# Expert products taken in quarters, with the next chunk's up product between the quarters of the down product

### What is the reference?

```python
# layer 0: one expert for a row, at most C rows an expert
hmid = jax.nn.relu(jnp.einsum('ecd,edf->ecf', buf, w1) + b1[:, None, :])
ybuf = jnp.einsum('ecf,efd->ecd', hmid, w2) + b2[:, None, :]
...
# layer 1: two experts for a row, weighted by w_dense
for e in range(E):
    h = jax.nn.gelu(xf @ W1[e] + b1[e], approximate=False)
    out = out + w_dense[:, e:e + 1] * (h @ W2[e] + b2[e])
```

### Which lines change?

TensorE takes a quarter of the up product of chunk n+1 and then the same quarter of the down product of chunk n, in turn. The hidden rows have four PSUM banks, one for each quarter; ScalarE activates them in place, and VectorE splits them from there, so that `hidden` in SBUF is gone. The two down products of a chunk share a bank, with one addition of the bias. The high and the low part of the weights are made in quarters, the two matrices in turn. Split rows and split hidden rows have two slots each; weights and rows are loaded a chunk earlier than before. The lines that are replaced stand in the kernel above.

```diff
+    nt, QF = CH // 128, 2
+    Q = KF // QF
+    PQ = PK // Q
...
+        bias_u = [sb(f"bias_up{h}", [128, KF]) for h in range(2)]
+        bias_y = [sb(f"bias_down{h}", [128, D]) for h in range(2)]
         rows = [sb(f"rows{h}", [128, nt, D]) for h in range(2)]
+        x_hi = [sb(f"x_hi{h}", [128, KD, CH], F32R) for h in range(2)]
+        x_lo = [sb(f"x_lo{h}", [128, KD, CH], F32R) for h in range(2)]
+        h_hi = [sb(f"h_hi{h}", [128, KF, CH], F32R) for h in range(2)]
+        h_lo = [sb(f"h_lo{h}", [128, KF, CH], F32R) for h in range(2)]
...
+        pT, pH, pY = ps("p_T"), [ps(f"p_H{i}") for i in range(Q)], [ps(f"p_Y{i}") for i in range(2)]
...
+        def part(w, p, q):
+            if p == 0:
+                return w.rearrange("p (i f) -> p i f", i=KD)[:, :, q * PQ // KD:(q + 1) * PQ // KD]
+            return w.rearrange("p (i f) -> p i f", i=1)[:, :, q * PQ:(q + 1) * PQ]
...
+                e0, e1, e2 = expert(0), expert(1), expert(2)
                 load_rows(0, 0)
+                load_rows(1, 1)
+                load_bias_u(e0, 0)
+                load_bias_y(e0, 0)
+                load_w(1, e1, 1)
+                load_bias_u(e1, 1)
+                sp.wait_ge(turned, 1)
+                load_rows(2, 0)
+                sp.wait_ge(w_lo[0], Q)
+                load_w(0, e2, 0)
+                with sp.Fori(0, chunks // 2 - 1) as r:
                     for h in range(2):
                         n, other = r * 2 + h, 1 - h
+                        e1, e2, e3 = expert(n + 1), expert(n + 2), expert(n + 3)
+                        sp.wait_ge(turned, n + 2)
+                        load_rows(n + 3, other)
+                        sp.wait_ge(w_lo[1], (n + 1) * Q)
+                        load_w(1, e2, h)
+                        sp.wait_ge(w_lo[0], (n + 2) * Q)
+                        load_w(0, e3, other)
...
+                def high(p, slot, q):
+                    s.activation(part(hi[p][slot][:, :], p, q), part(raw[p][slot], p, q), ACT.Copy).then_inc(w_hi[p], 1)
...
+                def step(n, h, r):
+                    other = 1 - h
+                    first_step, last_step = r is None, isinstance(n, int) and n == chunks - 2
+                    bias_loads = 1 if first_step else r + h + 1
+                    s.wait_ge(bias_u_in[other], bias_loads * 16)
+                    for q in range(Q):
+                        s.wait_ge(up, (n + 1) * Q + q + 1)
+                        for f in range(QF):
+                            cell = pH[q][:, f * CH:(f + 1) * CH]
+                            s.activation(cell, cell, act, bias=bias_u[other][:, QF * q + f:QF * q + f + 1])\
+                                .then_inc(acted, 1)
+                        s.wait_ge(w_in[1][other], bias_loads * 16)
+                        if not first_step:
+                            s.wait_ge(down, n * Q + q + 1)
+                        high(1, other, q)
+                        if not last_step:
+                            s.wait_ge(w_in[0][h], (1 if first_step else r + 2) * 16)
+                            high(0, h, q)
+                s.activation(warm, k.ones[0:P, 0:1], act)
+                s.wait_ge(w_in[0][0], 16)
+                for q in range(Q):
+                    high(0, 0, q)
+                step(-1, 1, None)
+                with s.Fori(0, chunks // 2 - 1) as r:
+                    for h in range(2):
+                        step(r * 2 + h, h, r)
+                        store(r * 2 + h, h)
...
+            @block.gpsimd
+            def _(g):
+                def low(p, slot, m, q):
+                    g.wait_ge(w_hi[p], m * Q + q + 1)
+                    g.tensor_tensor(part(lo[p][slot][:, :], p, q), part(raw[p][slot], p, q),
+                                    part(hi[p][slot][:, :], p, q).bitcast(F32), ALU.subtract).then_inc(w_lo[p], 1)
+                def step(n, h, last):
+                    for q in range(Q):
+                        low(1, 1 - h, n + 1, q)
+                        if not last:
+                            low(0, h, n + 2, q)
+                for q in range(Q):
+                    low(0, 0, 0, q)
+                step(-1, 1, False)
+                with g.Fori(0, chunks // 2 - 1) as r:
+                    for h in range(2):
+                        step(r * 2 + h, h, False)
+                step(chunks - 2, 0, True)
+            @block.vector
+            def _(v):
+                slots_free(v, 2, biased)
+                def split_x(m, slot):
+                    v.wait_ge(turned, m + 1)
+                    both = pT[:, :].rearrange("p (i n) -> p i n", n=CH)
+                    v.tensor_copy(x_hi[slot][:, :, :], both).then_inc(x_high, 1)
+                    v.wait_ge(x_high, m + 1)
+                    v.tensor_tensor(x_lo[slot][:, :, :], both, x_hi[slot][:, :, :].bitcast(F32), ALU.subtract)\
+                        .then_inc(x_split, 1)
+                def split_h(m, slot, q):
+                    fs = slice(QF * q, QF * (q + 1))
+                    held = pH[q][:, :].rearrange("p (f n) -> p f n", n=CH)
+                    v.wait_ge(acted, m * KF + QF * (q + 1))
+                    if not isinstance(m, int) or m > 1:
+                        v.wait_ge(down, (m - 1) * Q + q + 1)
+                    v.tensor_copy(h_hi[slot][:, fs, :], held).then_inc(h_high, 1)
+                    v.wait_ge(h_high, m * Q + q + 1)
+                    v.tensor_tensor(h_lo[slot][:, fs, :], held, h_hi[slot][:, fs, :].bitcast(F32), ALU.subtract)\
+                        .then_inc(h_split, 1)
+                def add_bias(n, h, r):
+                    v.wait_ge(bias_y_in[h], r * 16 + 16)
+                    v.wait_ge(y_out[h], r * 16 + 16)
+                    v.wait_ge(down, Q + n * Q + Q)
+                    v.tensor_tensor(y[h][:, :, :], pY[h][:, :].rearrange("p (t c) -> p t c", t=nt),
+                                    bias_y[h][:, :].unsqueeze(1).broadcast_to([128, nt, D]), ALU.add).then_inc(biased, 1)
+                split_x(0, 0)
+                split_x(1, 1)
+                for q in range(Q):
+                    split_h(0, 0, q)
+                with v.Fori(0, chunks // 2 - 1) as r:
                     for h in range(2):
                         n = r * 2 + h
+                        for q in range(Q):
+                            split_h(n + 1, 1 - h, q)
+                            if q == 1:
+                                split_x(n + 2, h)
+                        add_bias(n, h, r)
+                for q in range(Q):
+                    split_h(chunks - 1, 1, q)
+                add_bias(chunks - 2, 0, chunks // 2 - 1)
+                add_bias(chunks - 1, 1, chunks // 2 - 1)
             @block.tensor
             def _(pe):
+                slots_free(pe, Q, down)
...
+                def turn(m, slot, loads):
+                    pe.wait_ge(rows_in[slot], loads * 16)
+                    if not isinstance(m, int) or m:
+                        pe.wait_ge(x_split, m)
                     for i in range(KD):
                         for t in range(nt):
                             last = nc.tensor.transpose(pT[:, i * CH + t * 128:i * CH + (t + 1) * 128],
+                                                       rows[slot][:, t, i * 128:(i + 1) * 128], k.ident[:, :])
                     last.then_inc(turned, 1)
+                def first(m, slot, q):
+                    pe.wait_ge(w_lo[0], m * Q + q + 1)
+                    if q == 0:
+                        pe.wait_ge(x_split, m + 1)
+                    if not isinstance(m, int) or m:
+                        pe.wait_ge(h_split, (m - 1) * Q + q + 1)
+                    for f in range(QF):
+                        for i in range(KD):
+                            at = i * FF + (QF * q + f) * 128
+                            last = product(pH[q][:, f * CH:(f + 1) * CH],
+                                           (hi[0][slot][:, at:at + 128], lo[0][slot][:, at:at + 128]),
+                                           (x_hi[slot][:, i, :], x_lo[slot][:, i, :]), i == 0, i == KD - 1)
+                    last.then_inc(up, 1)
+
+                def second(n, h, q):
+                    pe.wait_ge(w_lo[1], n * Q + q + 1)
+                    pe.wait_ge(h_split, n * Q + q + 1)
+                    if q == 0:
+                        pe.wait_ge(biased, n + 1)
                     for t in range(nt):
+                        for f in range(QF * q, QF * (q + 1)):
                             at = slice(t * 128, (t + 1) * 128)
+                            last = product(pY[h][:, t * D:(t + 1) * D], (h_hi[h][:, f, at], h_lo[h][:, f, at]),
                                            (hi[1][h][:, f * D:(f + 1) * D], lo[1][h][:, f * D:(f + 1) * D]),
+                                           f == 0 and t == 0, f == KF - 1 and t == nt - 1)
+                    last.then_inc(down, 1)
+
+                turn(0, 0, 1)
+                turn(1, 1, 1)
+                for q in range(Q):
+                    first(0, 0, q)
```

(123 more changed lines are left out.)

### What does the profiler show before the change?

The page is one execution under the profiler, slowest core; times in us unless marked ns, Lnnn a source line. Parts: engine busy times, 40 slices in busy tenths (PEclk is TensorE's granted clock), DMA queues, the critical chain, the costliest instruction groups (busy, mean ns, idle before and its releaser), DMA issues. The chain is left out here.

```text
span 2890.0 us, 40909 instructions
## 1 busy us (share of the span) xinstructions
PE 1990.3 (69%) x9952; PEld 1540.8 (53%) x9952; DVE 1639.2 (57%) x3587; ACT 920.0 (32%) x1995; POOL 1739.2 (60%) x1318
## 2 busy tenths in 40 slices
PE   0777776877777698298829866776666048888860
PEld 0566653444434387288717744444445048888860
DVE  7765553555555523266666656666665136666652
ACT  0222220000000034144433355555553034555430
POOL 0588883777777600666541277777772566666656
PEclk9977786677787797599959978888896579999985
DMA  7000002333333500455410033333332345555544
GB/s 296 13 2 2 2 2 92 105 104 105 105 105 105 92 0 0 161 191 193 161 44 19 24 103 108 108 108 108 109 108 31 106 153 197 203 195 191 191 139 118
DMA packets 129054, 303.34 MB, mean 105 GB/s; under 512 B 39469, under 2 KB 79104, under 8 KB 115845
## 3 DMA queue, kind: packets, MB, share of 16 engines
q0 software_dynamic: 65536, 130.82, 17.7%
q1 hardware_dynamic: 43840, 152.01, 14.7%
q10 hardware_dynamic: 19650, 20.21, 2.1%
HBM read 256.29 MB, written 46.27 MB: 105 GB/s over the span
## 5 line engine op out<-in xcount | busy, mean ns | idle before, releaser
L804 PE MATMUL p_part<-edge_rows,one_hot 128*125 128x256 f32 x1664 | 627.2, 493 | 300.0 <-DVE one_hot L692 123.8
L804 PEld LDWEIGHTS p_part<-edge_rows,one_hot 128*125 128x125 f32 x1664 | 324.8, 229 | 564.7 <-DVE one_hot L692 208.7
L636 POOL DMA_INDIRECT edge_rows<-xn_d,gather_idx x416 | 393.6, 946 | 164.6 <-issue 123.6
L636 POOL DMA_INDIRECT edge_rows<-xj_d,gather_idx x416 | 394.3, 948 | 136.5 <-issue 118.5
L1228 POOL TENSOR_TENSOR w_lo_e<-w_raw_early,w_hi_e 128x2048 fp32r<-128x2048 f32 x72 | 331.4, 4620 | 122.7 <-ACT w_hi_e L1190 122.7
L342 POOL DMA_INDIRECT edges_d<-scatter_rec,scatter_idx x200 | 288.9, 1445 | 147.4 <-issue 138.3
L1264 DVE CAST h_hi_e<-hidden_e 128x512 fp32r<-128x512 f32 x192 | 232.7, 1212 | 107.5 <-ACT hidden_e L1211 107.5
L739 DVE TENSOR_TENSOR node_sums<-node_sums,p_part 125x256 f32 x416 | 175.1, 421 | 196.2 <-PE p_part L804 193.4
L1281 PE MATMUL p_Y_e<-w_hi_e,h_hi_e 128*128 128x256 f32 x768 | 233.9, 305 | 67.3 <-DVE h_lo_e L1266 53.7
L531 PE MATMUL p_sorted<-hot_tile,hot_row 125*128 125x416 f32 x800 | 226.2, 444 | 76.6 <-ACT hot_tile L368 50.8
L1211 ACT ACTIVATE hidden_e<-p_H_e,bias_e 128x256 f32<-128x256 f32 x384 | 161.2, 471 | 340.8 <-DVE h_lo_e L1266 175.4
(11 more groups left out here) (304 smaller groups left out, 3896.2 us busy)
## 6 DMA issues: line engine op xcount, KB each, us to landing
w_raw_early<-in_f_w SPq DMA_DIRECT2D x78, 1024.0 KB, 5.0
w_raw_e<-in_f_w SPq DMA_DIRECT2D x24, 1024.0 KB, 4.9
rows_e<-rows_d SPq DMA_DIRECT2D x50, 256.0 KB, 2.7
rows_d<-zero_rows SPq DMA_DIRECT2D x24, 512.0 KB, 9.8
y_d<-out_rows_e ACTq DMA_DIRECT2D x48, 256.0 KB, 3.1
edge_rows<-xn_d,gather_idx POOLq DMA_INDIRECT x416, 2.7
edge_rows<-xj_d,gather_idx POOLq DMA_INDIRECT x416, 2.8
bias_e<-in_f_b SPq DMA_DIRECT2D x50, 132.0 KB, 2.3
```

The costliest lines, as they stand in the source:

```text
L636: g.indirect_dma_start(out=rows[:, s, :], out_offset=None, in_=table, in_offset=bass.IndirectOffsetOnAxis(ap=idx[:, s // QT, s % QT:s % QT ...
L804: nc.tensor.matmul(part[s % 4][0:P, 0:D], hot[:, s, :], rows[:, s, 0:D], start=True, stop=True).then_inc(summed, 1)
```

### What were the times without the change?

| | |
|---|---|
| time, median of 3 runs | 2890.81 us (2888.51 to 2893.5) |
| span of the profiled execution | 2890.0 us, its granted TensorE clock 0.827 |
| PE busy | 1990.3 us, 69% |
| DVE busy | 1639.2 us, 57% |
| ACT busy | 920.0 us, 32% |
| POOL busy | 1739.2 us, 60% |
| expert stage of layer 0, first to last up product and beyond | about 1207 to 1438 us of the span |
| expert stage of layer 1 | about 2343 to 2799 us of the span |

### What happened to the run time?

The edit saved 3.9% of the run time.

| | before | after |
|---|---|---|
| time, median of 4 runs | 2890.4 us (2888.5 to 2893.5) | 2775.9 us (2772.3 to 2781.7) |
| ratio, 95% interval | | 0.9605 (0.959 to 0.962) |
| span of the profiled execution | 2890.0 us | 2777.5 us |
| expert stage of layer 0, from ScalarE's first operation to the last addition of a bias | 232.4 us | 194.6 us |
| the same of layer 1 | 457.7 us | 379.3 us |

The two stages together are 116.2 us shorter (690.1 to 573.9 us). That is the whole of the 114.5 us by which the median time fell. The spans of these two executions differ by 112.5 us, so outside the two stages the changed one took 3.7 us longer, which is within the spread of the runs (5.0 us before, 9.4 us after).

A forecast was written before the change was run, and what follows sets the result against it. The prediction took PE to bound the expert stages at some 11.5 us a chunk, the other engines fitting under it. 114 us from steady chunks plus 16 us from stage starts, 130 us off 2890.8 us, gave 2760 us, range 2738 to 2790.

The forecast's parts named there:

- the 4.00 us cast: Expert stages before the change: first h_hi of the next chunk takes 4.00 us while POOL works on the weights.
- The steady term: Expert stages: with PE at some 11.5 us a chunk without wait, 2.6 us saved over 44 steady chunks, 114 us.
- the way to a slower kernel: Eight short POOL operations a chunk cost 0.75 us each beyond their quarter: 15.2 us a chunk, about 2930 us; slower 0.03.
- The reading of the wait: Expert stages: PE waits after the up product for activation and split; the next chunk's up product fills that wait.
- the start's term: Start of each expert stage: quarters let the first product start earlier, chunks 0 and 1 overlap; 8 us a stage, 16 us.
- the one step that carried 114 of the 130 us: Expert stages: DVE's splits are late because of POOL; hidden rows in PSUM should take 2 x 0.69 us a quarter.

### Why was the prediction right, and where it was not?

**The cause of the gain.** The forecast said that VectorE was late with the split of the hidden rows because its reads in SBUF waited for GpSimd. VectorE reading the hidden rows from PSUM, where it does not wait for GpSimd, is the main cause of the measured outcome, and it is shown from both sides. With the hidden rows kept in PSUM as the only part of the change, the kernel took 2781.1 us, ratio 0.9614, next to 2775.9 us and 0.9605 for all of the change. With all of the change but that, it took 2901.2 us (one run), no faster than the 2894 us of the kernel before. In the trace the first cast of a chunk fell from 3.97 us to 0.69 us, though the operation itself is slower from PSUM (0.69 us) than from SBUF (0.42 us). One row was read loosely in the forecast: the 4.00 us cast that it names with GpSimd's 13.79 us in a row ran beside GpSimd's next work (2360.93 to 2370.13 us), which changes nothing in the argument.

The Trainium skill states a rule for this in "SBUF — State Buffer", section "Who interferes with whom". GpSimd and VectorE share a pair of SBUF ports. A VectorE copy or cast in a two-port mode contends for it with GpSimd, and whichever issues first has the pair for its whole instruction. A VectorE instruction with two SBUF inputs contends with a GpSimd instruction that reads SBUF, and one with at most one SBUF input outside the two-port modes does not. This case's traces agree: 3.97 us for the cast from SBUF and 4.97 us for the subtraction with both inputs in SBUF, 0.69 us for the cast from PSUM and for the subtraction with one input in PSUM.

**The pace.** Forecast 11.5 us a chunk, bounded by TensorE without a wait; measured 11.54 and 11.55 us with TensorE busy for 100.00 of 100 us. The steady term was 2.6 us over 44 chunks, 114 us; it measured 14.10 - 11.55 = 2.55 us, 112 us. The costs beside it were also near: eight parts on GpSimd were put at 10.2 us and start 1.25 us apart (10.0 us); so the way to a slower kernel, 0.75 us on each part, did not open: a part costs 1.30 us, 0.14 us over its quarter. ScalarE was put at 9 us a chunk and VectorE at 8 us; by the 100 us of layer 1 both are busy for about 7.4 us.

**The reading of the wait.** The forecast had TensorE wait in a turn with activation and split, and counted the next chunk's up product as what fills that wait. TensorE did wait, by some 2.4 us a chunk, but that wait came from VectorE's delay and went with it, so nothing was left to fill. This step was wrong; no number of the steady term hung on it, but the overlap in the start's term did. What set the 14.10 us was a ring without TensorE: GpSimd 9.2 us, then VectorE's split, ScalarE's last activations and weights, 4.9 us, then GpSimd again. Once VectorE no longer waits, the old order has no wait for TensorE either: 199.86 of 200 us busy with the hidden rows in PSUM alone. The changed kernel with up and down products in whole blocks took 2777.2 us. And buffers alone, four hidden tiles in SBUF, made it worse, 3078.7 us (one run): GpSimd then starts in the midst of the split.

**The start.** Forecast 8 us a stage, 16 us, from quarters of the first weights and the overlap of chunks 0 and 1; this is the term that was mis-sized. Stages that are 116.2 us shorter, less 112 us for the pace, leave 4 us in its place, 2 us a stage. By the runs even these need neither quarters nor overlap. With the hidden rows in PSUM alone, whole matrices split and no overlap, the stages are 114.8 us shorter and the pace accounts for 110 us, so that as much is left. There it is the first chunk, which takes 11.6 us and not 14.0 us from its first product to its first addition of a bias, because its splits do not wait either.

The overlap had nothing to fill: with the hidden rows in PSUM alone TensorE is busy for the whole of that first chunk, 11.60 of 11.60 us. As to the quarters, the first product did wait for the whole split of its weights. Before, it came 6.9 us after the stage's start, but its rows were ready only 0.9 us sooner in layer 0 and 2.4 us in layer 1, so that was all that quarters of weights could give. After, it came at 8.2 and 6.9 us: the loads of rows are issued 1.4 to 1.5 us later, behind three reads of expert numbers, and chunk 1 is transposed first. Undoing both brought the product 2.9 and 2.5 us sooner and the stages 0.9 and 1.7 us, and moved no time that the runs resolve (2775.7 us).

These rows of the kernel after show it: the loads of the rows come 2.0 us after ScalarE's first operation at 1206.87 us (0.5 us before the change), and the second set of transposes waits for the split of the first.

```profile
1208.87 0.92 SPq L1159 DMA_DIRECT2D rows_e<-rows_d  x2
...
1212.74 0.69 DVE L1284 CAST x_hi_e<-p_T_e 128x512 fp32r<-128x512 f32 x1 [48.36 <-PE p_T_e L1340]
1213.46 0.69 DVE L1286 TENSOR_TENSOR x_lo_e<-p_T_e,x_hi_e 128x512 fp32r<-128x512 f32 x1
1215.42 0.69 DVE L1284 CAST x_hi_e<-p_T_e 128x512 fp32r<-128x512 f32 x1 [1.27 <-PE p_T_e L1340]
```

In sum 2760 us was forecast and 2775.9 us measured: 130 us against 114.5 us. Of the difference the start is 12 us and the pace 2 us; the rest is within the spread of the runs. That the time fell inside the range was not luck: the one step that carried 114 of the 130 us held. The term for quarters and overlap alone came to about nothing.

### What carries over to other kernels?

Where a VectorE operation now and then takes as long as the GpSimd operation beside it, look at where its operands lie: reading one of them from PSUM cost 0.27 us a cast here and gave 2.5 us a chunk. Follow the ring before reordering TensorE's work: go from each wait back to what ended it until the chain closes. Here GpSimd's 9.2 us and the 4.9 us that had to pass before it could start again told the pace, though TensorE had the largest busy time. Added buffers that let GpSimd start sooner made things worse while the collision stood. A gain at a stage's start is only what the last of the inputs gives, so time each input of the first product apart.

### What did the runs show of the hardware that was not expected?

GpSimd slows down too: its whole-matrix subtraction took 4.95 to 4.97 us instead of 4.60 us where a VectorE operation on SBUF came in (four hidden tiles in SBUF), and its quarters 1.49 us (three of the four weight buffers) and 1.60 us (the fourth) in the median instead of 1.30 us with the change made but the hidden rows in SBUF. And TensorE's pace differed where it was busy all the time with 1.00 granted: with up and down products in whole blocks a chunk took 11.34 us in layer 1 but 11.70 us in layer 0, and in turns of quarters 11.55 and 11.54 us; the cause is open.
